# First attention: later weights held until the first key weight is in, TensorE's first products reordered, the second key group taken out by ScalarE

## The chip, the cores and the metric

One Trainium2 chip, all eight NeuronCores. Every core runs the same program. The metric is the device time of one execution in microseconds on the slowest core; a kernel's time is the median of several executions.

## The reference, cut to what matters

Four residual blocks follow each other on an activation `x` of 256 tokens x 256 features for each batch row: attention, feed-forward, attention, feed-forward. The change touches only the first.

```python
x = x + _L0_xattn_ref(_layernorm(x, axis=-1), ctx_2048, ctx_2048, mask_BxS2_if1, w_q, w_k, w_v, w_o, b_o)
x = x + _L0_ffn_ref(_layernorm(x, axis=-1), w1, w2, w3)      # ternary weights, int8-like activations
x = x + _L1_xattn_ref(_layernorm(x, axis=-1), ctx_2048, ...) # 16 heads of 128
x = x + _L1_ffn_ref(_layernorm(x, axis=-1), ...)             # 8 experts of rank 64
# _L0_xattn_ref: 32 query heads of 8 in 8 groups, one key and value head for each group
q = (Q @ w_q.T).reshape(B, S, G, HG, HD)
k = (K @ w_k.T).reshape(B, S, G, HD)
v = (V @ w_v.T).reshape(B, S, G, HD)
scores = jnp.einsum('bnghd,bmgd->bnghm', q, k) / scale       # then key mask, causal mask, softmax
out = jnp.einsum('bnghm,bmgd->bnghd', attn, v).reshape(B, S, D)
return out @ w_o.T + b_o
```

## The kernel before

The kernel is a chain of blocks, one for each part of the reference, each written as one instruction stream for each engine with semaphores between them. The first, `first_attention` (L229), runs from 0 to about 64 us and is where all edits lie. Names as in the code:

- **Loads.** SyncE (SP, L273 to L290) issues, in this order: `X` (the activations), `wk`, `wv` (key and value weights of the first attention, one semaphore `s_wk` for both), two mask rows, then without a wait the weights of everything later: `WVC`, `WKC`, `w12`, `w3`, `WK`, `WV`, `WQ`, tables, `WO`, `WA`, `WG`. ScalarE's own queue (L342 to L346) issues `CT` (the context, transposed), `wq`, `cols` (per-row scales and biases), `wo`, `bo`. GpSimd's issues the small `tri` and `mask1`.
- **Keys.** TensorE warms up with nine products on zeros (`keep_warm`, L85), waits for `CT` and for both `wk` and `wv`, and forms the keys (L516), which ScalarE (L352) and VectorE (L422 to L426) take apart into three bf16 terms, `kp`. VectorE first writes the mask's row of `kp` (L418), so the mask load stands before L422 in its order. TensorE turns the normalised `x` (L522).
- **Stacks.** With 0/1 matrices (`pick_k`, `pick_q`) TensorE lays the terms out for bf16 products: `stack_keys(0)` and `(1)` (L528) give groups 0,1 and 2,3 in banks 4 and 5, and VectorE's `keys(0)` and `keys(1)` (L431) take them out into `Km` with a scale and a bias for each row. The query product (L559), the value product (L563) and `stack_queries` (L534, the `JOBS`) follow; ScalarE takes the stacked queries out into `Qt` (L367).
- **Loop over eight groups** (L634 on). For group g TensorE writes three score tiles into banks 4 and 5 in turn (`maxima`, L576 to L581), VectorE reduces each to its maximum (L463), TensorE turns the maxima (L592), VectorE writes them into `Qt` (`rows`, L476), TensorE forms the scores again, transposed (L601 to L608), ScalarE exponentiates them (L388). Beside this, ScalarE sums |w12| in its first four steps (L394, after `in_w12`), and VectorE sums |w3| in the first two: in its order L484 for g = 0 stands behind the three reductions of group 0 and ahead of those of group 1, and waits for `w3` to have landed (L483).
- **GpSimd** prepares the 0/1 matrices, writes `CTS` (the context in two bf16 halves, L335, L337) and then splits every loaded weight in place, in the order of the loads (L826).

The order of the work around the change is written out by hand. `p.X`, `CT` and `wq` are 256 KB each with rows of 1 KB, `wk` and `wv` 64 KB each with rows of 256 bytes.

Of the kernel before, what the change touches and what calls it, by code (L numbers as in the profile page):

```python
# [228 lines left out]
def first_attention(p):  # L229
# [13 lines left out]
    with ExitStack() as c:  # L243
# [20 lines left out]
        bank = [p.pair[i // 2][:, i % 2 * 512:(i % 2 + 1) * 512] for i in range(8)]  # L264
        (s_x, s_ct, s_wk, s_wq, s_wo, s_m, s_cols, s_eng, s_zero, s_pick, s_var, s_sd, s_xn, s_dch, s_tr, s_xT, s_v, s_va, s_k, s_khi, s_kp, s_q, s_qhi, s_qp,
         s_valid, s_st, s_sk, s_kk, s_aq, s_cts, s_a, s_fa, s_nt, s_mr, s_s, s_e, s_pv, s_ot, s_t, s_ao, s_aoT, s_aot, s_y, s_xr, s_tern, s_abs, s_warm, s_tot) = \
            p.sems(c, "x0 ct0 wk0 wq0 wo0 m0 cols0 eng0 zero0 pick0 var0 sd0 xn0 dch0 tr0 xT0 v0 va0 k0 khi0 kp0 q0 qhi0 qp0 "
                      "valid0 st0 sk0 kk0 aq0 cts0 a0 fa0 nt0 mr0 s0 e0 pv0 ot0 t0 ao0 aoT0 aot0 y0 xr0 tern0 abs0 warm0 tot0")
        p.spent = range(s_x.num, s_tot.num + 1)

        with nc.Block() as block:
            @block.sync
            def _(sp):  # L273
                sp.dma_start(p.X[:, :, :], a["x"].rearrange("(t p) d -> p t d", p=P)).then_inc(s_x, 16)
                sp.dma_start(wk[:, :, :], a["wk0T"].rearrange("(k p) n -> p k n", p=P)).then_inc(s_wk, 16)
                sp.dma_start(wv[:, :, :], a["wv0T"].rearrange("(k p) n -> p k n", p=P)).then_inc(s_wk, 16)
                sp.dma_start(mask_i[:, :], a["mask_tok"]).then_inc(s_m, 16)
                sp.dma_start(mask_r[KR:KR + 1, :], a["mask_row"]).then_inc(s_m, 16)
                load_weights(p, sp, "WVC WKC")
                sp.dma_start(p.w12, a["w12T"].rearrange("(k p) n -> p k n", p=P)).then_inc(p.loaded["w12"], 16)  # L280
                sp.dma_start(p.w3, a["w3T"].rearrange("(k p) n -> p k n", p=P)).then_inc(p.loaded["w3"], 16)
                load_weights(p, sp, "WK WV WQ")
                sp.dma_start(p.ropeK[:, :, :], a["ropeK"]).then_inc(p.loaded["rope"], 16)
# [9 lines left out]
            def _(g):  # L293
# [112 lines left out]
            def _(v):  # L406
# [103 lines left out]
            def _(pe):  # L510
                pe.wait_ge(s_warm, 1)
                keep_warm(p, pe, bank[7][:, :], 9)
                pe.wait_ge(s_ct, 16)
                pe.wait_ge(s_wk, 32)
                for k in range(KD):
# [24 lines left out]
                def stacks(step):  # L540
                    nonlocal jobs
                    for kind, i in JOBS[step]:
# [1239 lines left out]
```

## Time and profile before

| | us |
|---|---|
| median of 3 runs | 210.61 |
| lowest, highest | 208.14, 211.41 |
| the profiled execution | 209.9 |
| its span on the slowest core (core 7) | 208.1 |
| spans of the eight cores | 203.4 to 208.1 |

The profile is of one execution. A span runs from the first to the last instruction of a core; 1.8 us of the profiled execution's time lie outside the longest one. Times of the trace count from the span's start. PE is TensorE (PEld its weight loads), ACT ScalarE, DVE VectorE, POOL GpSimd, SP SyncE.

### The profile page before, as it was taken

To read this page: it belongs to the slowest core of one execution; us is meant where nothing else is said; L and a number is where in the kernel's file an instruction comes from. 1 tells how busy PE (TensorE), PEld (TensorE's weight loads), DVE (VectorE), ACT (ScalarE), POOL (GpSimd) and SP (SyncE) were. 2 spreads that over 40 slices of the span, in tenths; PEclk is the share of its full clock that TensorE was granted. 3 is DMA by queue.
4 is the path that set the end of the run, shared out by engine and by line. 5 is a ranking of instruction groups with operands and counts; after the bars stand their busy time and mean duration, and the time that the engine had idled before them with its cause. 6 is when DMAs were issued, how large, how long until landed. Compare 5 with 4: busy or idle time off the path is not lost.

```text
span 208.1 us, 3873 instructions; the slowest of 8 cores (203.4 to 208.1 us)
## 1 busy us (share of the span) xinstructions
PE 185.0 (89%) x1516; PEld 132.3 (64%) x1516; DVE 139.7 (67%) x316; ACT 95.9 (46%) x197; POOL 91.3 (44%) x105
## 2 busy tenths in 40 slices
PE   7269699999899889759899988999899999999994
PEld 2158367655456644329793456777776997888872
DVE  4349787875794757876995658758564772865673
ACT  2011479955635621513537556564537474322220
POOL 8996066759400400300068999999970000000000
PEclk9757999999999958999996999999999999999999
DMA  5999999992000000039999100000000000000000
GB/s 113 245 287 302 320 297 298 298 306 95 2 3 0 0 0 0 3 83 260 298 304 335 61 3 0 3 0 0 3 2 0 3 3 0 0 3 2 3 0 25
DMA packets 11608, 20.61 MB, mean 99 GB/s; under 512 B 1732, under 2 KB 7494, under 8 KB 11334
## 3 DMA queue, kind: packets, MB, share of 16 engines
q1 hardware_dynamic: 10374, 19.48, 30.6%
q10 hardware_dynamic: 928, 0.79, 1.5%
q0 software_dynamic: 288, 0.10, 0.5%
q8 instruction: 12, 0.20, 0.4%
q14 instruction: 6, 0.05, 0.1%
HBM read 20.33 MB, written 0.13 MB: 98 GB/s over the span
## 4 chain that ended last, share of the span: by engine, by line
PE 38%; DVE 9%; ACT 7%; issue 2%; DVEq 0%
PE d L1652 9%; PE d L1667 4%; PE c L1271 3%; PE c L1246 3%; ACT E L1016 3%; PE c L1303 3%; PE d L1601 2%; DVE ropeT L1117 2%; PE d L1587 1%; PE c L1258 1%; PE d L85 1%; ACT ropeT L1024 1%; PE d L1661 1%; PE c L1225 1%; PE c L1290 1%
## 5 line engine op out<-in xcount | busy, mean ns | idle before, releaser
L826 POOL TENSOR_TENSOR kv_room<-kv_room 128x512 bf16<-128x512 f32 x6 | 6.6, 1118 | 46.6 <-DVE kv_room L1093 17.0
L463 DVE TENSOR_REDUCE NM<-pair 128x2 bf16<-128x512 f32 (+1 forms) x24 | 15.8, 687 | 5.2 <-PE pair L578 3.1
L1652 PE MATMUL d<-zm,WB 128*128 128x256 bf16 x168 | 19.3, 273 | 0.0
L1652 PEld LDWEIGHTS d<-zm,WB 128*128 128x128 bf16 x168 | 16.3, 98 | 1.9
L1016 ACT ACTIVATE E<-c,bias,rq 128x512 f32<-128x512 f32 x16 | 12.3, 774 | 5.5 <-DVE bias L1108 5.5
L1246 PE MATMUL c<-kv_room,QT 128*128 128x512 bf16 x48 | 14.6, 423 | 0.1
L1117 DVE TENSOR_TENSOR ropeT<-c,ropeT 128x512 bf16<-128x512 f32 x16 | 10.7, 684 | 5.6 <-ACT ropeT L1024 5.6
L826 POOL TENSOR_TENSOR WB<-WB 128x448 bf16<-128x448 f32 x16 | 14.3, 937 | 0.0
L1024 ACT ACTIVATE ropeT<-c 128x512 bf16<-128x512 f32 x16 | 9.2, 598 | 9.4 <-PE c L1258 9.4
L79 ACT ACT_TABLE_LOAD x8 | 10.3, 1283 | 3.5 <-issue 3.4
L1103 DVE TENSOR_REDUCE nm<-c 128x1 f32<-128x512 f32 x16 | 10.6, 681 | 1.5 <-PE c L1247 1.5
L1271 PE MATMUL c<-kv_room,ropeT 128*128 128x128 bf16 x144 | 10.1, 218 | 1.2 <-DVE ropeT L1117 1.2
L1271 PEld LDWEIGHTS c<-kv_room,ropeT 128*128 128x128 bf16 x144 | 8.9, 96 | 2.8 <-DVE ropeT L1117 1.8
L85 PE MATMUL pair<-warm 128*128 128x512 bf16 x31 | 9.1, 441 | 1.3 <-POOL warm L294 1.3
L1667 PE MATMUL d<-WQ,WDA 128*128 128x256 bf16 x84 | 10.3, 273 | 0.0
L1258 PE MATMUL c<-identf,E 128*128 128x128 f32 x64 | 9.1, 273 | 0.0
L388 ACT ACTIVATE kv_room<-pair 128x512 f32<-128x512 f32 x15 | 8.0, 618 | 2.5 <-PE pair L602 2.5
L1667 PEld LDWEIGHTS d<-WQ,WDA 128*128 128x128 bf16 x84 | 8.1, 98 | 1.2 <-DVE WQ L1544 0.2
L826 POOL TENSOR_TENSOR WO<-WO 128x4096 bf16<-128x4096 f32 x1 | 7.0, 7017 | 3.8 <-DMA WO<-WO_in 3.8
L826 POOL TENSOR_TENSOR WQ<-WQ 128x4096 bf16<-128x4096 f32 x1 | 7.0, 7017 | 3.5 <-DMA WQ<-WQ_in 3.5
L476 DVE CAST Qt<-pair 2x512 bf16<-2x512 f32 x8 | 5.6, 697 | 3.9 <-PE pair L592 3.8
L1246 PEld LDWEIGHTS c<-kv_room,QT 128*128 128x128 bf16 x48 | 4.9, 106 | 4.8 <-issue 1.3
(310 smaller groups left out, 477.3 us busy)
## 6 DMA issues: line engine op xcount, KB each, us to landing
WB<-WB_in SPq DMA_DIRECT2D x1, 3584.0 KB, 17.6
WQ<-WQ_in SPq DMA_DIRECT2D x1, 2048.0 KB, 16.2
WO<-WO_in SPq DMA_DIRECT2D x1, 2048.0 KB, 21.7
WG<-WG_in SPq DMA_DIRECT2D x1, 1792.0 KB, 16.5
WDA<-WDA_in SPq DMA_DIRECT2D x1, 1792.0 KB, 25.0
raw<-w12T_in SPq DMA_DIRECT2D x1, 1408.0 KB, 15.9
WA<-WA_in SPq DMA_DIRECT2D x1, 1024.0 KB, 23.8
WD<-WD_in SPq DMA_DIRECT2D x1, 896.0 KB, 20.4
```

The lines of the kernel that those rows point to most:

```text
L85: pe.matmul(out, p.warm[:, 0:P], p.warm[:, :], start=True, stop=True)
L463: v.tensor_reduce(out, src, AX.X, ALU.max, negate=True).then_inc(s_fa, 1)
L826: return g.tensor_tensor(half(words, 1), words_f32(words), half(words, 0), ALU.subtract)
L1016: act.activation(E[:, u % 2, h, :], Sb(h)[:, :], ACT.Exp, bias=bias[:, u % 2, h:h + 1], scale=rq[:, 1, REP1 * u + h:REP1 * u + h + 1], acc ...
L1024: act.activation(PTs[:, i % 4, 0, :], turned(u, k)[:, :], ACT.Copy).then_inc(s_phi, 1)
L1103: ch.add(v.tensor_reduce(nm[:, u % 2, h:h + 1], Sb(h)[:, :], AX.X, ALU.max, negate=True))
L1117: v.tensor_tensor(PTs[:, i % 4, 1, :], turned(u, k)[:, :], PTs[:, i % 4, 0, :], ALU.subtract).then_inc(s_plo, 1)
L1246: pe.matmul(Sb(h)[:, :], half(QT[:, REP1 * u + h, :, :], x), half(p.KT[:, u, :, :], y), start=(i == 0), stop=False)
L1258: mm = pe.transpose(turned(u, k)[:, h * P:(h + 1) * P], E[:, u % 2, h, k * P:(k + 1) * P], p.identf[:, :])
L1271: mm = pe.matmul(bank[6][:, h * P:(h + 1) * P], PTs[:, i % 4, x, h * P:(h + 1) * P], half(p.V[:, k, u * HD1:(u + 1) * HD1, :], y), start=( ...
L1652: mm = pe.matmul(lora(m, w), half(p.WB[:, w, t, m * P:(m + 1) * P, :], x), zm[:, y, w, t, :], start=(i == 0), stop=(i == 3 * ET1 - 1))
L1667: mm = pe.matmul(ranks(t), half(p.WDA[:, m, t * P:(t + 1) * P, :], x), HW[:, y, m, :], start=(m == 0 and i == 0), stop=(m == MT1 - 1 and i ...
```

## The change

The weights of everything later are issued only after `wk` has landed. `wk` and `wv` move from SP's queue to ACT's, `wq` from ACT's to SP's, `wo` and `bo` from ACT's to SP's behind `WK WV`; the two mask rows swap places. `wv` gets its own semaphore. TensorE's warm-up grows from 9 to 15 products; its value product moves from behind the query product to ahead of `stack_keys(0)`, `stack_keys(1)` moves from ahead of the query product to behind it, and the waits ahead of the loop are split (value matrices only from s = 2). `keys(1)` is taken from VectorE; ScalarE does it with two activations of the same form. GpSimd's `CTS` waits for both halves of the query terms.

```diff
             def _(sp):
                 sp.dma_start(p.X[:, :, :], ...).then_inc(s_x, 16)
-                sp.dma_start(wk[:, :, :], ...).then_inc(s_wk, 16)
-                sp.dma_start(wv[:, :, :], ...).then_inc(s_wk, 16)
+                sp.dma_start(wq[:, :, :], ...).then_inc(s_wq, 16)
+                sp.dma_start(mask_r[KR:KR + 1, :], a["mask_row"]).then_inc(s_m, 16)
                 sp.dma_start(mask_i[:, :], a["mask_tok"]).then_inc(s_m, 16)
-                sp.dma_start(mask_r[KR:KR + 1, :], a["mask_row"]).then_inc(s_m, 16)
+                sp.wait_ge(s_wk, 16)
                 load_weights(p, sp, "WVC WKC")
                 sp.dma_start(p.w12, ...).then_inc(p.loaded["w12"], 16)
                 sp.dma_start(p.w3, ...).then_inc(p.loaded["w3"], 16)
-                load_weights(p, sp, "WK WV WQ")
+                load_weights(p, sp, "WK WV")
+                sp.dma_start(wo[:, :, :], ...).then_inc(s_wo, 16)
+                sp.dma_start(bo[:, :], a["bo0"]).then_inc(s_wo, 16)
+                load_weights(p, sp, "WQ")
...
             def _(g):
                 g.wait_ge(s_ct, 16)
+                g.wait_ge(s_qp, 6)
                 g.tensor_copy(p.CTS[:, 0, :, :], CT[:, :, :]).then_inc(s_cts, 1)
...
             def _(act):
                 act.dma_start(CT[:, :, :], ...).then_inc(s_ct, 16)
-                act.dma_start(wq[:, :, :], ...).then_inc(s_wq, 16)
+                act.dma_start(wk[:, :, :], ...).then_inc(s_wk, 16)
                 act.dma_start(cols[:, :], a["cols"]).then_inc(s_cols, 16)
-                act.dma_start(wo[:, :, :], ...).then_inc(s_wo, 16)
-                act.dma_start(bo[:, :], a["bo0"]).then_inc(s_wo, 16)
+                act.dma_start(wv[:, :, :], ...).then_inc(s_wv, 16)
...
                 act.wait_ge(s_cols, 16)
+                act.wait_ge(s_sk, 2)
+                for e in range(2):
+                    act.activation(Km[:, e, 2:4, :], bank[5][0:ROWS, :].rearrange("p (g n) -> p g n", g=2), ACT.Identity,
+                                   scale=cols[:, e:e + 1], bias=cols[:, 2 + e:3 + e]).then_inc(s_ka, 1)
...
             def _(v):
                 keys(0)
-                keys(1)
...
             def _(pe):
                 pe.wait_ge(s_warm, 1)
-                keep_warm(p, pe, bank[7][:, :], 9)
+                keep_warm(p, pe, bank[7][:, :], 15)
                 pe.wait_ge(s_ct, 16)
-                pe.wait_ge(s_wk, 32)
+                pe.wait_ge(s_wk, 16)
...
+                pe.wait_ge(s_wv, 16)
+                for t in range(TB):
+                    for k in range(KD):
+                        mm = pe.matmul(bank[0][:, t * KR:(t + 1) * KR], CT[:, k, t * P:(t + 1) * P], wv[:, k, :], ...)
+                mm.then_inc(s_v, 1)
                 pe.wait_ge(s_pick, 2 * len(TERMS0) + 1)
                 pe.wait_ge(s_kp, 3)
                 pe.wait_ge(s_valid, 4)
-                for b in range(2):
-                    stack_keys(b, bank[4 + b], s_sk)
+                stack_keys(0, bank[4], s_sk)
                 pe.wait_ge(s_wq, 16)
                 pe.wait_ge(s_xT, 1)
                 for h in range(2):
                     for k in range(KD):
                         mm = pe.matmul(bank[3 - h][:, 0:S], wq[:, k, h * P:(h + 1) * P], xT[:, k, :], ...)
                     mm.then_inc(s_q, 1)
-                for t in range(TB):
-                    for k in range(KD):
-                        mm = pe.matmul(bank[0][:, t * KR:(t + 1) * KR], CT[:, k, t * P:(t + 1) * P], wv[:, k, :], ...)
-                mm.then_inc(s_v, 1)
+                stack_keys(1, bank[5], s_sk)
                 pe.wait_ge(s_qp, 3)
                 stacks(0)
...
-                pe.wait_ge(s_kk, 2 * 2)
-                pe.wait_ge(s_va, 1)
                 for s in range(G0 + 2):
+                    if s == 0:
+                        pe.wait_ge(s_kk, 2)
+                        pe.wait_ge(s_ka, 2)
+                    if s == 2:
+                        pe.wait_ge(s_va, 1)
```

## Rows read from the trace of the kernel before

**Rows 1.** The page: the span in 40 slices of 5.2 us (core 7).
```profile
PEclk9757999999999958999996999999999999999999
```
**Rows 2.** Timeline of PE, core 7, the first 21 us (start, us, what, idle before).
```profile
1.33 3.71 PE L85 MATMUL pair<-warm 128*128 128x512 bf16 x9 [1.33 <-POOL warm L294]
8.93 1.94 PE L516 MATMUL pair<-CT,wk 128*64 128x256 f32 x4 [3.89 <-DMA wv<-wv0T_in]
...
13.48 2.77 PE L528 MATMUL pair<-kp,pick_words 65*99 65x256 bf16 x12 [1.56 <-DVE kp L426]
16.04 2.99 PE L559 MATMUL pair<-xT,wq 128*128 128x256 f32 x8
```
**Rows 3.** Timeline of DVE, core 7, up to the second set of maxima.
```profile
11.28 0.28 DVE L418 TENSOR_SCALAR kp<-mask_r 1x256 bf16<-1x256 int32 x1 [3.65 <-DMA mask_r<-mask_row_in]
...
11.67 0.41 DVE L422 TENSOR_TENSOR kr<-pair,kp 64x256 f32<-64x256 f32 x1
...
15.08 2.97 DVE L431 TENSOR_SCALAR Km<-pair,cols 99x512 bf16<-99x512 f32 x4 [1.70 <-PE pair L528]
...
22.12 1.98 DVE L463 TENSOR_REDUCE NM<-pair 128x4 bf16<-128x512 f32 x3 [1.07 <-PE pair L578]
24.37 0.95 DVE L484 TENSOR_REDUCE asum<-raw 128x1 f32<-128x768 f32 x1 [0.27 <-DMA raw<-w3T_in]
```
**Rows 4.** Timeline of ACT, core 7.
```profile
17.99 0.38 ACT L357 ACTIVATE qp<-pair 128x256 bf16<-128x256 f32 x1 [5.44 <-PE pair L559]
...
20.66 1.28 ACT L367 ACTIVATE Qt<-pair,cols 99x512 bf16<-99x512 f32 x2 [1.21 <-PE pair L534]
...
27.83 0.78 ACT L369 ACTIVATE Km<-pair,cols 99x512 bf16<-99x512 f32 x1
```
**Rows 5.** Timeline of SP's queue, core 7: the first issue behind the new wait.
```profile
3.21 0.39 SPq L181 DMA_DIRECT2D WVC<-WVC_in  x1
```
**Rows 6.** DMA issues, core 7: KB, us from issue to landing.
```profile
raw<-w3T_in SPq DMA_DIRECT2D x1, 768.0 KB, 16.9
...
wk<-wk0T_in SPq DMA_DIRECT2D x1, 64.0 KB, 5.3
```
**Rows 7.** Windows of core 7: stretch, busy PE, PEld, DVE, ACT, POOL, PEclk, DMA share, GB/s.
```profile
1.00:2.00 1.00, 0.67 (x2) 0.28 (x3) 0.93 (x1) 0.00 (x0) 1.00 (x7) 1.00 0.02 5
...
2.00:24.37 22.37, 16.18 (x73) 10.95 (x72) 12.94 (x31) 5.10 (x10) 16.30 (x37) 0.77 0.95 271
...
8.93:18.00 9.07, 7.50 (x25) 5.58 (x26) 4.92 (x9) 0.98 (x3) 8.84 (x17) 0.50 0.98 288
27.00:45.00 18.00, 17.42 (x136) 11.78 (x137) 14.09 (x22) 16.80 (x31) 10.58 (x4) 1.00 0.98 299
```
**Rows 8.** Core 3: the window up to its w3's landing, the first sum of w3, GpSimd in the next block.
```profile
2.00:20.07 18.07, 13.39 (x50) 8.76 (x49) 11.62 (x24) 3.53 (x7) 16.08 (x37) 1.00 0.98 275
...
23.80 0.94 DVE L484 TENSOR_REDUCE asum<-raw 128x1 f32<-128x768 f32 x1
...
67.58 2.20 POOL L826 TENSOR_TENSOR kv_room<-kv_room 128x512 bf16<-128x512 f32 x2 [15.09 <-POOLq L271]
```
**Rows 9.** Core 0: the first sum of w3, and GpSimd in the next block.
```profile
27.15 0.94 DVE L484 TENSOR_REDUCE asum<-raw 128x1 f32<-128x768 f32 x1
...
70.94 1.04 POOL L826 TENSOR_TENSOR kv_room<-kv_room 128x512 bf16<-128x512 f32 x1 [17.00 <-POOLq L271]
```
**Rows 10.** Timeline of PE, core 4: two groups of products at the high clock.
```profile
14.21 1.48 PE L528 MATMUL pair<-kp,pick_words 65*99 65x256 bf16 x12 [1.69 <-issue]
15.53 1.89 PE L559 MATMUL pair<-xT,wq 128*128 128x256 f32 x8
```
**Rows 11.** Timeline of POOL, core 7: the split of the third weight.
```profile
25.76 1.90 POOL L826 TENSOR_TENSOR WK<-WK 128x1024 bf16<-128x1024 f32 x1 [6.72 <-DMA WK<-WK_in]
```
**Rows 12.** Timeline of PE, core 7: the first products of the feed-forward.
```profile
74.11 4.88 PE L796 MATMUL pair<-W,hqT 128*128 128x512 bf16 x16 [0.52 <-DVE hqT L751]
```
**Rows 13.** Timeline of PE, core 3: the same products at the high clock.
```profile
73.34 2.56 PE L796 MATMUL pair<-W,hqT 128*128 128x512 bf16 x16 [0.52 <-DVE hqT L751]
```

More of the change, by code:

```diff
@@ L264, in first_attention @@
         bank = [p.pair[i // 2][:, i % 2 * 512:(i % 2 + 1) * 512] for i in range(8)]
[L265 to L268, printed above, removed]
+        (s_x, s_ct, s_wk, s_wv, s_wq, s_wo, s_m, s_cols, s_eng, s_zero, s_pick, s_var, s_sd, s_xn, s_dch, s_tr, s_xT, s_v, s_va, s_k, s_khi, s_kp, s_q, s_qhi, s_qp,
+         s_valid, s_st, s_sk, s_kk, s_ka, s_aq, s_cts, s_a, s_fa, s_nt, s_mr, s_s, s_e, s_pv, s_ot, s_t, s_ao, s_aoT, s_aot, s_y, s_xr, s_tern, s_abs, s_warm, s_tot) = \
+            p.sems(c, "x0 ct0 wk0 wv0 wq0 wo0 m0 cols0 eng0 zero0 pick0 var0 sd0 xn0 dch0 tr0 xT0 v0 va0 k0 khi0 kp0 q0 qhi0 qp0 "
+                      "valid0 st0 sk0 kk0 ka0 aq0 cts0 a0 fa0 nt0 mr0 s0 e0 pv0 ot0 t0 ao0 aoT0 aot0 y0 xr0 tern0 abs0 warm0 tot0")
         p.spent = range(s_x.num, s_tot.num + 1)
@@ L274, in _ @@
                 sp.dma_start(p.X[:, :, :], a["x"].rearrange("(t p) d -> p t d", p=P)).then_inc(s_x, 16)
-                sp.dma_start(wk[:, :, :], a["wk0T"].rearrange("(k p) n -> p k n", p=P)).then_inc(s_wk, 16)
-                sp.dma_start(wv[:, :, :], a["wv0T"].rearrange("(k p) n -> p k n", p=P)).then_inc(s_wk, 16)
+                sp.dma_start(wq[:, :, :], a["wq0T"].rearrange("(k p) n -> p k n", p=P)).then_inc(s_wq, 16)
+                sp.dma_start(mask_r[KR:KR + 1, :], a["mask_row"]).then_inc(s_m, 16)
                 sp.dma_start(mask_i[:, :], a["mask_tok"]).then_inc(s_m, 16)
-                sp.dma_start(mask_r[KR:KR + 1, :], a["mask_row"]).then_inc(s_m, 16)
+                sp.wait_ge(s_wk, 16)
                 load_weights(p, sp, "WVC WKC")
@@ L281, in _ @@
                 sp.dma_start(p.w3, a["w3T"].rearrange("(k p) n -> p k n", p=P)).then_inc(p.loaded["w3"], 16)
-                load_weights(p, sp, "WK WV WQ")
+                load_weights(p, sp, "WK WV")
+                sp.dma_start(wo[:, :, :], a["wo0T"].rearrange("(k p) n -> p k n", p=P)).then_inc(s_wo, 16)
+                sp.dma_start(bo[:, :], a["bo0"]).then_inc(s_wo, 16)
+                load_weights(p, sp, "WQ")
                 sp.dma_start(p.ropeK[:, :, :], a["ropeK"]).then_inc(p.loaded["rope"], 16)
@@ L342, in _ @@
                 act.dma_start(CT[:, :, :], a["ctxT"].rearrange("(k p) n -> p k n", p=P)).then_inc(s_ct, 16)
-                act.dma_start(wq[:, :, :], a["wq0T"].rearrange("(k p) n -> p k n", p=P)).then_inc(s_wq, 16)
+                act.dma_start(wk[:, :, :], a["wk0T"].rearrange("(k p) n -> p k n", p=P)).then_inc(s_wk, 16)
                 act.dma_start(cols[:, :], a["cols"]).then_inc(s_cols, 16)
-                act.dma_start(wo[:, :, :], a["wo0T"].rearrange("(k p) n -> p k n", p=P)).then_inc(s_wo, 16)
-                act.dma_start(bo[:, :], a["bo0"]).then_inc(s_wo, 16)
+                act.dma_start(wv[:, :, :], a["wv0T"].rearrange("(k p) n -> p k n", p=P)).then_inc(s_wv, 16)
                 act.wait_ge(s_eng, 3)
@@ L548, in stacks @@
                         jobs += 1
+                pe.wait_ge(s_wv, 16)
+                for t in range(TB):
+                    for k in range(KD):
+                        mm = pe.matmul(bank[0][:, t * KR:(t + 1) * KR], CT[:, k, t * P:(t + 1) * P], wv[:, k, :], start=(k == 0), stop=(k == KD - 1))
+                mm.then_inc(s_v, 1)
                 pe.wait_ge(s_pick, 2 * len(TERMS0) + 1)
@@ L560, in _ @@
                     mm.then_inc(s_q, 1)
-                for t in range(TB):
-                    for k in range(KD):
-                        mm = pe.matmul(bank[0][:, t * KR:(t + 1) * KR], CT[:, k, t * P:(t + 1) * P], wv[:, k, :], start=(k == 0), stop=(k == KD - 1))
-                mm.then_inc(s_v, 1)
+                stack_keys(1, bank[5], s_sk)
                 pe.wait_ge(s_qp, 3)
```

## The prediction

> **What bounds the kernel now.** I began with the page's slices, where TensorE's clock is at half in part of the first four (digits 7, 5, 7 behind the 9) and full in nearly all the rest [rows 1]. The change lies in that beginning, so I read the timelines of the slowest core, core 7, from 0 to 28 us. TensorE ends its warm-up at 5.04, stands 3.89 us until `wv` has landed at 8.93, and then works at the low clock (0.50, 1.2 GHz) up to 18 [rows 2, 7]. From there one chain runs: key product 1.94, ScalarE's copy, VectorE's three steps from 11.67 (behind the mask row, which waited 3.65 for its load), key stacks 2.77, query product 2.99, ScalarE's first `Qt` at 20.66, first maxima at 22.12 [rows 2 to 4]. Then comes what I hold to be the hinge: the sum of |w3| stands in VectorE's order between the maxima of group 0 and of group 1, and on core 7 it began at 24.37 because `w3` landed then, 0.27 after VectorE was free [rows 3]. So two chains, one of computing (24.10) and one of loading (24.37), meet there.
>
> Does time won there reach the end? Core 0 begins that sum at 27.15, core 3 at 23.80, 3.35 later; GpSimd's first job of the next block is at 70.94 and 67.58, 3.36 later [rows 8, 9]. One for one. The loop in between is held by ScalarE and TensorE, busy 16.80 and 17.42 of 18 us from 27 to 45 [rows 7], and nothing in the diff shortens that.
>
> **The change part by part.** Sums are for core 7 of the profiled execution.
>
> *Start of the key product.* It needs the end of the warm-up and `wk`. Nine warm-up products take 3.71, so 0.41 each [rows 2]; fifteen end at 1.33 + 6.2 = 7.5, or at 5.04 + 6 x 0.21 = 6.3 if the last six run at twice the pace. `wk` is issued at nearly the same time as before and lands 5.3 later, about 6.6 [rows 6]; it now follows `CT` rather than `X`, of the same size. Start 6.6 to 7.5 instead of 8.93. The product costs 1.94 at the low clock, about 1.0 at the high one (core 4's key stacks took 1.48 where core 7's took 2.77, a factor 0.53 [rows 2, 10]). With the copy (0.38, as for `qp` [rows 4]) the keys are out at 8.0 to 9.9.
>
> *The mask row* landed at 11.28 behind 1152 KB of first loads (four of 256, two of 64). `wo` is taken out from among them, 896 are left: (11.28 - 2.0) x 896 / 1152 = 7.2, so 9.2 if these loads set its time; with 0.28 and a gap VectorE's L422 can start at 9.6. So it starts at 9.6 to 9.9, not 11.67. To the first stack it took 13.48 - 11.67 = 1.81 [rows 2, 3]: 11.4 to 11.7.
>
> *TensorE's order.* Half the key stacks 0.74 to 1.4, query product 1.89 to 2.99, the other half 0.74 to 1.4 [rows 2, 10]: 14.8 to 17.5. The value product, moved ahead of the stacks, fits in TensorE's wait for `kp` (9.5 to 11.4). VectorE loses half of 2.97, 1.5 us [rows 3]; its `keys(0)` lies beside the query product. ScalarE takes on 2 x 0.78 (the same form in the loop [rows 4]), having idled 5.44 ahead of `qp` before; but this now stands in its order ahead of the first `Qt`: 16.4 to 19.1. First `Qt` 0.64: 17.0 to 19.7. First tile 0.6 (21.49 is where ScalarE's 0.64 ended before, 22.12 the reduction), three maxima 1.98: **VectorE free at 19.6 to 22.3**, 1.8 to 4.5 earlier than 24.10. If the cover over ScalarE's new work were gone it would cost 1.6; the range holds that.
>
> *The load of w3.* Up to and with `w3`, 4352 KB (4.46 MB) are queued. By 24.37 the DMA had moved 22.37 x 271 = 6.06 MB [rows 7]: 1.6 MB that stand behind `w3` overtook part of it, 5.3 us at 300 GB/s. On core 3 it is 18.07 x 275 = 4.97 MB by 20.07, so 0.5 MB or 1.7 us [rows 8]. The lag is there by 11.28 on core 7, when the mask row, behind 1152 KB, landed.
> The Trainium skill ("DMA: Bandwidth & Descriptors", "Why a DMA increments its semaphore by 16 and not by 1") says that a DMA runs on up to 16 engines that end independently and counts as landed only with the last. By that the lag is that of the slowest share, and the average hides it; the rows agree in that far more had moved than was queued ahead.
> With the hold, `WVC` is issued at about 6.6 instead of 3.21 [rows 5]. The first issue (0.75) had bytes moving from 2.0 (5 GB/s up to then [rows 7]), so the stream resumes near 7.9; 3200 KB (3.28 MB) at 0.30 MB/us is 10.9: the average share is in at 18.8. Adding a lag of 1.7 to 5.3: 20.5 to 24.1, middle 22.3. A second way: without `wo` the first loads shrink by 256 of 1152, 2.06 us of the 9.28 that they took; 24.37 - 2.06 = 22.3. I take **22.3**. Ends: 20.5, and, if the whole queue moves by the issue's 3.4 us less `wo`'s 0.26 MB (0.9 us), 24.37 + 2.5 = 26.9.
>
> *Nothing, with its cover.* GpSimd's `CTS` (about 1.7 us) and two splits now wait for the query terms; it idled 6.72 ahead of the third split [rows 11], enough for some 3 us of delay, and `CTS` is read near 59 us. `wo`, `bo` behind `WV` land near 28, are read after 60. The values are asked for at s = 2 only, and are ready before that. Behind SP's new wait queues everything later, but only `w12` and `w3` have a reader within 25 us.
>
> *Sum.* The w3 sum starts at the later of 22.3 and 19.6 to 22.3: 22.3 instead of 24.37, 2.1 us earlier. 209.9 - 2.1 = **207.8**. The profiled execution lies 0.7 under the median of the runs shown (210.61, range 208.14 to 211.41). Other cores were held by computing (core 0 at 27.15) and gain more, 3 to 5 us; in runs in which one of them ends last the gain is nearer 3, so I set 207.8 against the median too.
>
> **The rivals.**
> *A: computing decides, w3 is in time.* If the hold lets all shares start level, `w3` lands near core 3's lag, 20.5, and the sum starts at 20.3 to 20.5: 4.0 earlier, **205.9**. For it: core 3 shows the small lag, and the slow shares fell behind among the small first loads. Against it: the slow shares may still be at those loads when `WVC` comes.
> *B: w3 lands when it did* (24.1 to 24.4): **209.9**, and two or three us of won compute turn into a wait on VectorE.
> *C: the other side, the hold reaches w3.* Place: VectorE's wait for `w3` ahead of group 1. Price: landing at 26.9, 2.5 later than 24.37: **212.4**. It decides once `w3` lands after 24.37, that is when the gap in the stream costs more than `wo`'s 0.9 us and the smaller lag give. For it: the stream ran at a share of 0.95 from 2.0 to 24.37 [rows 7], so little idle time is there to absorb a gap. Against it: until 8.93 the queues were still at the first loads, so the issue at 3.21 was early by some 4 us.
> *D: TensorE's clock falls in the new stall.* TensorE would have its tiles of group 1 written by about 19.5 and stand until VectorE frees one, 22.3 + 0.95 + 0.65 = 23.9: 4.4 us. It stood 3.89 before 8.93 and then showed 0.50 for 9 us [rows 2, 7]. Price by the feed-forward, where the same products took 4.88 at 0.50 on core 7 and 2.56 on core 3: 2.3 us [rows 12, 13], so 207.8 + 2.3 = **210.1**. Against it: ScalarE and VectorE share the loop's bound there.
> The Trainium skill ("TensorE: Matmul & The Clock Gate", "What's actually happening") has the throttled clock as the default that activity lifts; by this rule the longer warm-up pays only while work follows it closely, and a new idle stretch can take it back. Rows 2 and 7 agree for the first stretch.
>
> **How the numbers follow.** Forecast (w3 at 22.3) 0.40; A 0.24; B 0.10; C 0.14; D 0.12. The range that holds 8 in 10 reaches from within A, 204.4 (a sum that starts at 19.6 gives 205.1, and a core whose lag is small as well some less), to short of C, 211.8. Faster by over 2% means below 206.4: most of A and the lower part of the forecast, 0.32. Slower by over 2% is above 214.8, beyond even C: 0.04, for C and D together. Within 2%: 0.64. Two per cent, 4.2 us, is about what a measurement of this kernel can tell from no change.
>
> **What would show each step.** The key product starts at 6.5 to 7.5, at the high clock. VectorE's L422 starts near 9.7; if near 11.3, the mask row stayed late. ScalarE's two new activations lie at 15 to 19. The w3 sum has an idle time put down to the DMA of `w3` of 0.5 to 2.5 us: with none, A holds; with more than 3, B or C. The window from 20 to 30 shows 0.50 if D holds. The distance from the w3 sum to the end of the span stays at 183.7 on core 7 (180 to 184 on all). The prediction is wrong if `w3` lands later than 24.4 or earlier than 20.5, or if the loop itself changes its pace.

## The result, and the profile after

The changed kernel takes 210.84 us (median of 20 runs) beside 209.5 us for the kernel before on the same chips: ratio 1.008, 95% interval 1.006 to 1.010. The forecast was 207.8 us: faster where it came out slower. The profiled execution of after took 211.69 us, its slowest core, 7 again, 209.9. Of three kernels below (e2, f2, p3) the profile is of an execution in which some cores ran a few per cent slower than the others; the ratios leave such executions out. The page's slices of core 7 (5.2 us each), the first DMA line from before, the rest from after:

```profile
GB/s 113 245 287 302 320 297 298 298 306 95 2 3 0 0 0 0 3 83 260 298 304 335 61 3 0 3 0 0 3 2 0 3 3 0 0 3 2 3 0 25
...
PEclk9999859999999976999999999999999999999999
...
GB/s 112 70 270 275 300 352 284 288 298 290 3 3 0 0 0 0 3 0 258 294 328 382 67 3 0 0 3 0 3 2 0 3 3 0 0 3 2 3 0 25
```

The clock is full where it was half [rows 1], and dips in slices five and six instead; the second slice of the DMA moves 70 GB/s instead of 245. The timeline of PE, core 7 (start, length, what, idle before):

```profile
1.33 4.90 PE L85 MATMUL pair<-warm 128*128 128x512 bf16 x15 [1.33 <-POOL warm L297]
8.07 1.05 PE L521 MATMUL pair<-CT,wk 128*64 128x256 f32 x4 [1.84 <-DMA wk<-wk0T_in]
...
11.36 0.83 PE L533 MATMUL pair<-kp,pick_words 65*99 65x256 bf16 x6 [0.67 <-POOL pick L332]
12.03 1.89 PE L568 MATMUL pair<-xT,wq 128*128 128x256 f32 x8
...
27.52 0.61 PE L586 MATMUL pair<-Km,Qt 99*128 99x512 bf16 x1 [7.36 <-DVE NM L468]
27.92 0.42 PE L587 MATMUL pair<-tri,identb 128*128 128x256 bf16 x1
28.14 1.49 PE L539 MATMUL pair<-qp,pick_words 128*99 128x256 bf16 x6
```

and of DVE, same core:

```profile
9.11 0.28 DVE L425 TENSOR_SCALAR kp<-mask_r 1x256 bf16<-1x256 int32 x1
...
17.49 1.98 DVE L468 TENSOR_REDUCE NM<-pair 128x4 bf16<-128x512 f32 x3 [1.13 <-PE pair L584]
25.92 0.95 DVE L489 TENSOR_REDUCE asum<-raw 128x1 f32<-128x768 f32 x1 [6.44 <-DMA raw<-w3T_in]
26.79 1.28 DVE L468 TENSOR_REDUCE NM<-pair 128x4 bf16<-128x512 f32 x2
28.38 0.69 DVE L468 TENSOR_REDUCE NM<-pair 128x2 bf16<-128x512 f32 x1 [0.32 <-PE pair L587]
31.37 0.70 DVE L481 CAST Qt<-pair 2x512 bf16<-2x512 f32 x1 [2.29 <-PE pair L598]
```

The first `rows` of before, for comparison:

```profile
28.05 0.70 DVE L476 CAST Qt<-pair 2x512 bf16<-2x512 f32 x1 [0.84 <-PE pair L592]
```

Three things stand there, against [rows 2, 3]. The computing chain is faster than before: query product 1.89 instead of 2.99, first maxima at 17.49 instead of 22.12. All of it, 4.6 us, ends in front of the sum of |w3|: VectorE waits 6.44 us for `w3`, which is in at 25.92 instead of 24.37. And behind the wait TensorE, idle for 7.36 us, works at the low clock (0.61 for a score product, 1.49 for six query stacks), so the first `rows` comes 5.45 us behind the sum; before it was 3.68 (24.37 to 28.05). Landing 1.55 later and 1.8 of slow products put the loop 3.3 us behind, at 31.37.

Where the load went is in the windows of core 7 (length, then PE, PEld, DVE, ACT, POOL busy, granted clock, DMA share, GB/s):

```profile
6.00:8.00 2.00, 0.23 (x2) 0.00 (x0) 1.00 (x4) 0.29 (x1) 2.00 (x9) 1.00 0.54 100
8.00:9.00 1.00, 0.93 (x4) 0.47 (x4) 0.92 (x3) 0.01 (x1) 1.00 (x5) 1.00 0.01 2
9.00:10.00 1.00, 0.89 (x9) 0.81 (x8) 0.94 (x4) 0.49 (x2) 1.00 (x2) 1.00 0.00 0
10.00:11.00 1.00, 0.69 (x7) 0.55 (x5) 0.91 (x4) 0.48 (x1) 0.85 (x4) 1.00 0.04 8
11.00:12.00 1.00, 0.64 (x6) 0.67 (x7) 0.26 (x1) 0.00 (x0) 1.00 (x4) 1.00 0.76 254
12.00:20.00 8.00, 6.78 (x46) 4.99 (x44) 5.91 (x13) 3.95 (x7) 5.09 (x10) 1.00 1.00 290
```

and in SP's timeline:

```profile
7.95 0.37 SPq L181 DMA_DIRECT2D WVC<-WVC_in  x1
```

`WVC` is issued at 7.95, as `wk` lands (before 3.21 [rows 5]); next to nothing moves until about 11 (0 to 8 GB/s from 9 to 11). This core's DMA engines stand for 3 us with most of 20.6 MB still to bring. By issue and latency (the DMA view of each core) `w3` is in at 20.2 to 25.9, mean 22.9 over the eight cores; before it was 20.1 to 24.6, mean 22.9. So the hold cost what the moved `wo` gave back, and the latest core, which makes the time, got the worse of it.

The other cores show why the mean stands still. Core 6, the neighbour of core 7, and core 7 itself:

```profile
8.00:10.00 2.00, 1.18 (x12) 1.07 (x11) 1.54 (x4) 0.60 (x1) 2.00 (x7) 1.00 1.03 343
8.00:10.00 2.00, 1.83 (x12) 1.27 (x12) 1.86 (x6) 0.50 (x3) 2.00 (x6) 1.00 0.00 1
```

`WVC` is issued at 6.0 to 6.75 on cores 0, 2, 4 and 6, and there more than 40 GB/s move again 0.9 to 1.3 us later (read in windows of 0.25 us); on 1, 3, 5 and 7 it is issued at 7.45 to 7.95, and that takes 2.3 to 3.05 us. From 8 to 10 the first four cores move 307 to 372 GB/s, the others 0 to 24, where in before all eight move 248 to 306. `w3` is in at 20.2 to 21.9 on the first four and at 23.7 to 25.9 on the others, 3.5 to 5.4 apart in each pair (0 and 1, 2 and 3, 4 and 5, 6 and 7), where before has 0.9 to 2.4. The time shows the same: over the executions behind the ratio the mean core's span is 205.8 us in after, and 205.5 to 206.1 in four sets of before, but the slowest core's is 209.1 against 207.2 to 208.1, and two neighbours differ by 3.9 against 1.0 to 1.4. By these spans after is slower because its cores lie further apart, not because its mean core is late.

### The profile page after: what moved, and what is told of

It reads as the page before. It is cut to its first block, busy times and chain, and to the rows that moved or that the text cites. A ratio compares the mean times of both kernels' runs of the same rounds, so it can differ in the third digit from the quotient of the medians.

```text
span 209.9 us, 3886 instructions; the slowest of 8 cores (200.1 to 209.9 us)
## 1 busy us (share of the span) xinstructions
PE 182.9 (87%) x1522; PEld 131.5 (63%) x1522; DVE 138.2 (66%) x314; ACT 97.6 (46%) x199; POOL 91.2 (43%) x105
## 4 chain that ended last, share of the span: by engine, by line
PE 37%; DVE 9%; ACT 7%; issue 2%; DVEq 0%
PE d L1661 9%; PE d L1676 4%; PE c L1280 3%; ACT E L1025 3%; PE c L1312 3%; PE c L1255 2%; PE d L1610 2%; DVE ropeT L1126 2%; PE d L1596 1%; PE c L1267 1%; PE d L85 1%; PE d L1670 1%; ACT ropeT L1033 1%; PE c L1234 1%; PE c L1299 1%
## 5 line engine op out<-in xcount | busy, mean ns | idle before, releaser
L586 PE MATMUL pair<-Km,Qt 99*128 99x512 bf16 x16 | 6.3, 394 | 8.2 <-DVE NM L468 8.2
L1255 PE MATMUL c<-kv_room,QT 128*128 128x512 bf16 x48 | 13.0, 388 | 0.1
L85 PE MATMUL pair<-warm 128*128 128x512 bf16 x37 | 10.3, 428 | 1.3 <-POOL warm L297 1.3
L374 ACT ACTIVATE Qt<-pair,cols 99x512 bf16<-99x512 f32 x8 | 5.6, 710 | 9.8 <-PE pair L539 9.8
## 6 DMA issues: line engine op xcount, KB each, us to landing
WQ<-WQ_in SPq DMA_DIRECT2D x1, 2048.0 KB, 17.4
WA<-WA_in SPq DMA_DIRECT2D x1, 1024.0 KB, 23.4
```

The source lines that it names most:

```text
L85: pe.matmul(out, p.warm[:, 0:P], p.warm[:, :], start=True, stop=True)
L1255: pe.matmul(Sb(h)[:, :], half(QT[:, REP1 * u + h, :, :], x), half(p.KT[:, u, :, :], y), start=(i == 0), stop=False)
```

## The experiments

All ratios are to the kernel before, with the 95% interval. Means over the eight cores of each profiled execution (us): start of the first maxima; idle time ahead of the w3 sum; `w3` in (issue plus latency); last `rows` of the loop; GpSimd's first job of the next block.

| kernel | maxima | idle | w3 in (latest) | last rows | next block | ratio |
|---|---|---|---|---|---|---|
| before | 22.9 | 0.0 | 22.9 (24.6) | 53.5 | 69.0 | 1 |
| after | 16.8 | 4.1 | 22.9 (25.9) | 53.1 | 68.9 | 1.008 |
| e1, no hold | 20.3 | 0.5 | 21.9 (23.9) | 51.6 | 68.1 | 0.995 |
| e4, warm products in the stall | 16.8 | 4.3 | 23.1 (25.4) | 52.1 | 68.5 | 1.007 |
| p1, load lists of before | 20.4 | 1.0 | 23.2 (25.0) | 52.3 | 68.4 | 0.995 |
| p4, before + hold | 22.6 | 0.1 | 23.1 (24.6) | 53.3 | 68.8 | 1.002 |
| p3, w12 and w3 first | 16.5 | 0.9 | 18.7 (21.5) | 48.6 | 68.6 | 1.003 |
| h1, no hold, no CTS wait | 22.6 | 0.0 | 21.7 (23.8) | 53.3 | 68.9 | 0.998 |
| h2, before + hold + CTS wait | 20.8 | 1.2 | 23.7 (25.6) | 53.1 | 69.6 | 1.008 |
| h3, hold on X | 16.8 | 2.5 | 21.3 (23.6) | 51.5 | 68.0 | 0.997 |
| e2, w3 sums later | 16.7 | 0 | 23.2 (25.9) | 48.1 | 69.1 | 1.010 |
| e3, both sums later | 16.6 | 0 | 23.5 (26.1) | 47.4 | 69.6 | 1.014 |
| f1, e3 + splits behind | 16.8 | 0 | 23.4 (25.4) | 47.5 | 67.8 | 1.003 |
| f2, e3 + WA split behind | 16.9 | 0 | 22.9 (26.1) | 47.7 | 65.9 | 0.995 |
| f4, before + sums later, splits behind | 22.7 | 0 | 22.6 (24.3) | 53.4 | 73.8 | 1.035 |
| g1, f2 without hold | 19.5 | 0 | 21.2 (23.0) | 50.3 | 66.2 | 0.993 |
| g2, p1 + sums later, WA behind | 20.6 | 0 | 22.2 (24.0) | 51.4 | 66.9 | 0.993 |

### The hold and the wait for w3

**e1** takes the hold out: 0.995 (0.991 to 0.999).

```diff
-                sp.wait_ge(s_wk, 16)
```

> The changed kernel without SP's wait for wk, all else as changed. Theory 1 (the hold delays w3, and the longer stall of TensorE behind it drops its clock): WVC is issued near 3.5 instead of 7.95 on the slowest core, w3 lands at 21.5 to 23.5 instead of 25.9, VectorE's idle time ahead of the w3 sum falls from 6.4 to 2 to 4 us, TensorE's clock falls on fewer cores; 206.5 to 209 us, 0.980 to 0.995 of the kernel before. Rival (the new order of the first loads, or the wk that now stands behind CT on ACT's queue, makes w3 late): w3 still lands at 25 or later and the time stays at 210.5 to 211.5.

The DMA no longer stands; `w3` is in 1 us earlier on the mean, 2 on the latest core, and the idle time goes from 4.1 to 0.5. But the first loads now share the DMA with the later ones, `wk` lands up to 9.7, and the first maxima come 3.5 later than with the hold. Within the changed kernel the hold costs 2.8 us ((1.0083 - 0.9948) x 209.5): it is the part that loses. The spread falls with it: neighbours differ by 1.9 us in span, in after by 3.9.

**p1** is the computing part alone: load lists as before, but a semaphore each for `wk` and `wv`. 0.995 (0.991 to 0.998).

```diff
-                sp.dma_start(wq[:, :, :], ...).then_inc(s_wq, 16)
-                sp.dma_start(mask_r[KR:KR + 1, :], a["mask_row"]).then_inc(s_m, 16)
+                sp.dma_start(wk[:, :, :], ...).then_inc(s_wk, 16)
+                sp.dma_start(wv[:, :, :], ...).then_inc(s_wv, 16)
...
-                sp.wait_ge(s_wk, 16)
...
```

> The change without its loads: all load lists as in the kernel before (wk and wv each with its semaphore), with the 15 warm-up products, the new order of TensorE, ScalarE's second key group, the later CTS and the split waits. Theory 1: the key product starts when wk lands (near 6.5) instead of wv (8.93), the mask row lands at 11.3 as before, first maxima near 19 to 20, the w3 sum at 22.5 to 24.4 when w3 lands as before, TensorE's stall is 2 to 4 us: 208 to 210 us, 0.990 to 1.002. Rival (the new orders cost something by themselves, so the change's loss is not in the loads): 210.5 to 212.

The same time as e1, though `w3` is in 1.3 later on the mean; what the place of `wo` gives to `w3` doesn't show in the time.

**p4** is the other half: before, with SP waiting for `wk` and `wv` ahead of `WVC`. 1.002 (0.998 to 1.006).

```diff
+                sp.wait_ge(s_wk, 32)
                 load_weights(p, sp, "WVC WKC")
```

> The kernel before, with the hold alone: SyncE waits for wk and wv (both needed, s_wk 32, in at about 9 us) ahead of WVC's issue. Nothing is computed in another order. Theory (the hold is what puts w3 late: the DMA engines run dry and the whole later queue moves by the delay of the issue less the slack of the first loads): WVC is issued at 8 to 9 instead of 3.2, 5 to 6 us later; w3 lands 2.5 to 5 us later on the cores whose loads were last, so the w3 sum begins at 26.5 to 29 on most cores with 2 to 5 us of idle time ahead of it, ratio to before 1.010 to 1.025. Rival (the issue before was early by 4 us and costs nothing; my forecast's second way): w3 sum at 24 to 25.5, ratio 0.997 to 1.004.

My theory missed: `WVC` went out at 6.9 to 8.6 and `w3` came only 0.2 later on the mean. `wo` is still among the first loads here, so these lasted until about 8, and the issue came close to their end: on core 7 `WVC`, issued at 7.46, moved bytes from 8.5, 158 GB/s from 8 to 9.5 where after had 1. Over the eight cores the rate was under 40 GB/s for 1.2 us on the mean (4 to 13, in windows of 0.25 us), in after for 2.2; and the first maxima came only 0.3 earlier, so nobody waited. Yet `wk` and `wv` were in earlier and the key product began at 7.4 to 8.7 (before 8.3 to 11.8). What held the rest is the subject of h1 and h2: on core 7 two of VectorE's steps on `qp` took 1.55 and 2.00 us.

**h3** lets SP wait for `X` instead of `wk`: 0.997 (0.994 to 1.001), `w3` 1.6 earlier on the mean.

```diff
-                sp.wait_ge(s_wk, 16)
+                sp.wait_ge(s_x, 16)
```

> The changed kernel with the hold on X, which lands 1.3 to 2.1 us ahead of wk, instead of on wk. Theory (the hold's cost is the gap in the DMA between the last of the first loads and the first bytes of WVC, 3 us on core 7): the gap shrinks by 1.3 to 2 us, w3 lands 0.5 to 1.5 us earlier (mean over the cores 21.9 to 22.4 instead of 22.9, latest 24 to 25 instead of 25.9), ratio to before 0.997 to 1.004, between the changed kernel (1.008) and that without the hold (0.995). Rival (what counts is only that a hold stands there, for instance by the order in which the cores' loads meet): w3 as in the changed kernel, ratio 1.006 to 1.010.

The gap it is: the rate is under 40 GB/s for 0.7 us on the mean instead of 2.2, `WVC` goes out at 4.1 to 7.3 instead of 6.0 to 8.0, the first maxima stay at 16.8, and 1.1 of the 1.35% that separate after from e1 are gone.

**e4** puts 20 warm-up products into PE's stall ahead of group 1: 1.007 (1.003 to 1.010).

```diff
                         maxima(s, (0, 1))
+                    if s == 1:
+                        keep_warm(p, pe, bank[1][:, :], 20)
```

> The changed kernel with 20 more warm-up products on zeros (4.3 us at the high clock) in TensorE's stream between the second tile and the third tile of group 1, where it stands idle for 7.4 us on the slowest core. The load is as late as before. Theory 1: the clock does not fall on the cores whose stall is up to some 7 us, VectorE's way from the first w3 sum to the first rows shrinks from 5.45 to near 3.7 us, and 1 to 2.5 us of the time come back: 208.3 to 210 us, 0.993 to 1.002. Rival (the clock costs nothing because ScalarE bounds the loop, the late w3 is all): 210.5 to 211.5, as the changed kernel.

PE and DVE, core 7:

```profile
20.00 4.48 PE L85 MATMUL pair<-warm 128*128 128x512 bf16 x20
26.49 0.39 PE L586 MATMUL pair<-Km,Qt 99*128 99x512 bf16 x1 [2.02 <-DVE NM L468]
26.72 0.27 PE L587 MATMUL pair<-tri,identb 128*128 128x256 bf16 x1
26.83 0.82 PE L539 MATMUL pair<-qp,pick_words 128*99 128x256 bf16 x6
```
```profile
24.89 0.95 DVE L489 TENSOR_REDUCE asum<-raw 128x1 f32<-128x768 f32 x1 [5.42 <-DMA raw<-w3T_in]
...
28.57 0.70 DVE L481 CAST Qt<-pair 2x512 bf16<-2x512 f32 x1 [0.84 <-PE pair L598]
...
55.41 2.84 DVE L496 TENSOR_SCALAR mean<-mean 128x3 f32<-128x3 f32 x1
```

Sum to `rows` is 3.68 again: the slow clock was 1.8 us of core 7 (on core 3 it stayed, with 5.23). But hardly any of it reaches the end: the time is the rival's, though not for the rival's reason. On core 7 the last line says where it went: a step on three numbers for each partition took 2.84 us; before it took 0.17 on seven cores. Core 1 paid 2.38 there, the other six 0.17 to 0.71.

### GpSimd behind the wait that I priced at nothing

**h1** is e1 without GpSimd's new wait: 0.998 (0.995 to 1.002).

```diff
-                g.wait_ge(s_qp, 6)
                 g.tensor_copy(p.CTS[:, 0, :, :], CT[:, :, :]).then_inc(s_cts, 1)
```

> The changed kernel without the hold and without GpSimd's wait for the query terms ahead of CTS. Theory (GpSimd's CTS steps and its first two splits, 5.5 us in a row from about 13.2 to 19, shut out VectorE's two steps that write qp, and the wait of the change is what keeps them apart): on the cores on which the query product is ready early, a step of VectorE on qp takes 1.5 to 2 us instead of 0.29 or 0.43 and ends when a split ends, qp is complete at 19.5 to 20.3 on every core, the first maxima come at 21.5 to 22.5 at the earliest, and the ratio to before rises from 0.995 to 0.998 to 1.003. Rival (the wait is only tidiness, as I priced it at nothing): the steps keep 0.29 and 0.43, first maxima at 17.4 to 22.4 as without the hold alone, ratio 0.993 to 0.997.

Timeline of core 5, GpSimd and VectorE:

```profile
15.23 1.89 POOL L833 TENSOR_TENSOR WVC<-WVC 128x1024 bf16<-128x1024 f32 x1
...
15.73 1.54 DVE L445 CAST qp<-qr 128x256 bf16<-128x256 f32 x1
17.08 1.94 POOL L833 TENSOR_TENSOR WKC<-WKC 128x1024 bf16<-128x1024 f32 x1
17.30 2.00 DVE L447 TENSOR_TENSOR qp<-qr,qp 128x256 bf16<-128x256 f32 x1
```

In after these two steps take 0.29 and 0.43 on nearly all cores. Here the first ends 0.15 us after the first split, the second 0.28 after the second. The first maxima fall back to 22.6, where before has them: GpSimd's row of `CTS` and splits up to 19 is a floor under the computing chain, and the wait on `s_qp` takes it away. The Trainium skill ("SBUF — State Buffer", "Who interferes with whom") says that VectorE and GpSimd share a port pair as an exclusive lock, for VectorE's casts and scalar steps in their two-port modes and for two inputs out of SBUF, and that the later one stands until the whole instruction of the other is over; the runs agree, with 1.54 for 0.29 and 2.00 for 0.43.

**h2** adds that wait to p4: 1.008 (1.004 to 1.011).

```diff
                 g.wait_ge(s_ct, 16)
+                g.wait_ge(s_qp, 6)
```

> The kernel before with the hold (SyncE waits for wk and wv) and with GpSimd's wait for the query terms ahead of CTS. With the hold alone the keys came 1 us earlier, but VectorE's qp steps took 1.55 and 2.00 us and the query stacks stood at 19.2 on all cores. Theory (GpSimd's splits took that second and more): the steps take 0.29 and 0.43, qp is complete at 16.5 to 18.5, the first maxima come at 19.5 to 21.5 instead of 22 to 23.1, and VectorE then waits for w3 (in at 21 to 24.6) on most cores; ratio to before 0.995 to 1.003. Rival (GpSimd doesn't matter): stacks stay at 19.2, first maxima at 22 to 23, ratio 1.000 to 1.004.

The two steps take 0.29 and 0.43 on all cores and the maxima come 1.8 earlier than in p4, as the theory said; but the time is worse than its range. `w3` is now waited for on seven cores, and DVE of core 6 shows after's pattern:

```profile
25.61 0.95 DVE L486 TENSOR_REDUCE asum<-raw 128x1 f32<-128x768 f32 x1 [2.65 <-DMA raw<-w3T_in]
...
30.83 0.70 DVE L478 CAST Qt<-pair 2x512 bf16<-2x512 f32 x1 [2.29 <-PE pair L594]
```

Behind this wait TensorE's clock falls as in after: its six query stacks take 1.49 us, and `rows` comes 5.22 behind the sum. So the hold alone is harmless (p4) and faster computing alone is too (p1, with the change's new orders), and together they lose even without the new orders. GpSimd's wait alone on the kernel before was not run.

### The second bound

**e2** moves the two sums of |w3| to groups 3 and 4; **e3** moves ScalarE's sums of |w12| by two steps as well. 1.010 (1.006 to 1.014) and 1.014 (1.009 to 1.019).

```diff
-                    if g < 2:
+                    if 3 <= g < 5:
...
-                    if s < len(ABS):
+                    if 2 <= s < 2 + len(ABS):
```

> The changed kernel with VectorE's two sums of |w3| moved from groups 0 and 1 to groups 3 and 4. Theory 1: the stall of 6.4 us is gone, the loop follows the first maxima at 17.5; what is next is ScalarE's sum of |w12| in its first step (w12 lands near 21.3, 1.2 us late for it now), so the loop starts 3 to 4.5 us earlier than in the kernel before, and TensorE's clock stays at 2.4 GHz: 204.5 to 207.5 us, 0.975 to 0.990. Rival (the time is lost elsewhere: in the loop itself, in the blocks behind, in the loads' contention): 209 to 211.

> As e2, and ScalarE's four sums of |w12| moved from its steps 0 to 3 to its steps 2 to 5. Theory 1: no reader of w12 or w3 within the first 25 us, so the whole gain of the computing chain (first maxima 4.6 us earlier) reaches the end: 203.5 to 206 us, 0.970 to 0.983. If ScalarE bounds the loop in steps 4 and 5, where the sums of w12 now lie beside those of w3, 0.3 to 1 us less. Rival as in e2: 209 to 211.

The first hunk is e2's, e3 has both. Every wait for `w3` is gone, the loop ends 5 to 6 us earlier than before, and the time is longer still, outside both expected ranges. Core 4 of e3:

```profile
47.24 7.02 POOL L835 TENSOR_TENSOR WO<-WO 128x4096 bf16<-128x4096 f32 x1 [4.43 <-DMA WO<-WO_in]
48.98 5.29 DVE L496 TENSOR_SCALAR mean<-mean 128x3 f32<-128x3 f32 x1
54.21 3.60 POOL L835 TENSOR_TENSOR WA<-WA 128x2048 bf16<-128x2048 f32 x1
54.52 5.83 DVE L500 TENSOR_SCALAR raw<-raw,inv 128x1408 f32<-128x1408 f32 x3
```

The steps of VectorE that scale the ternary weights of the next block (L496, L500) stand behind GpSimd's splits of `WO` and `WA`: 5.29 us for 0.17, until 54.27, where the `WO` split ends (54.26); then 5.83 for 2.75. In before the last split ended at 52.4 to 55.7 and the steps began at 54.3 to 57.7. Seven cores missed it by 0.3 to 3.7 us; core 4 did not, its step ending with the split at 55.7:

```profile
52.10 3.60 POOL L826 TENSOR_TENSOR WA<-WA 128x2048 bf16<-128x2048 f32 x1
54.35 1.37 DVE L491 TENSOR_SCALAR mean<-mean 128x3 f32<-128x3 f32 x1
```

The split follows the loads, not the loop, so an earlier loop runs into it.

**f1** lets the splits of `WO` and `WA` wait for the ternary steps, **f2** that of `WA` alone (both on e3). 1.003 (1.000 to 1.006) and 0.995 (0.991 to 0.999). f2's edit of GpSimd is shown; f1 has `WO` behind the wait too.

```diff
-                split_weights(p, g, "WVC WKC WK WV WQ WO WA")
+                split_weights(p, g, "WVC WKC WK WV WQ WO")
+                g.wait_ge(s_tern, 12)
+                split_weights(p, g, "WA")
```

> As e3 (the changed kernel with the sums of w12 and w3 moved behind), and GpSimd holds its splits of WO and WA (7.02 and 3.60 us) until VectorE has made the ternary weights. Theory 2, formed on e2 and e3: VectorE's scalar steps ahead of the feed-forward (L496, 0.17 us in the kernel before, 3.4 to 5.3 in e3; L500, 2.75 and 5.83) stand behind GpSimd's split of WO or WA, which reads and writes the same memory; the earlier loop ends inside those splits. Then L496 takes 0.17, L500 2.75 on every core, and from the last rows to the output product it is 11.5 us again instead of 15 to 20. The block then ends when GpSimd does, near 67 instead of 73: 203.5 to 206.5 us, 0.968 to 0.985. Rival (these steps are long for another reason, such as the table or the clock): 212 to 214, as e3.

> As f1, but WO is split when it has landed and only WA waits. Theory 2: on cores where WO lands at 47 VectorE still stands behind its split (L496 3 to 5 us, until about 54), where it lands at 41 it does not; L500 2.75 everywhere. GpSimd ends earlier than in f1. 205 to 209 us, 0.975 to 0.995. Rival: 212 to 214.

With both behind, the steps take 0.17 and 2.75 on all cores, but 10.6 us of splits hold GpSimd until 66 to 68, and f1 misses its range (0.968 to 0.985). With `WA` alone, a core on which the `WO` split began at 40.54 keeps 0.17, two on which it began at 47.89 still pay 4.50 and 5.19; f2 lies at the slow end of its range. **f4** is f1's edit on the kernel before, a control: 1.035 (1.028 to 1.042), slower than its range.

> The kernel before, without the change, with the three edits of f1: sums of w12 and w3 moved behind, WO and WA split behind the ternary weights. Theory: in the kernel before the loop was held by computing on most cores (w3 was 0.27 late on one), and its ternary steps began when GpSimd had just ended, so these edits alone give 0 to 1 us, and GpSimd's later end may take 1 or 2: 208.5 to 211.5, 0.995 to 1.010. If it gives what f1 gives, the change under study has no part in f1's gain.

The splits begin at 62 to 63 there and hold the next block until 73 to 74: the move pays only where the loop is early.

**p3** issues `w12` and `w3` ahead of `WVC` and `WKC`, hold kept: 1.003 (0.999 to 1.007).

> The changed kernel with w12 and w3 issued ahead of WVC and WKC, behind the same hold; 1 MB less is queued ahead of w3. Theory 1 (in the changed kernel the w3 wait alone eats the computing gain): w3 is in 3.5 us earlier, the w3 sum begins at 19.5 to 21.5 on all cores, with under 1 us of idle time ahead of it, PE's stall of 7.4 us becomes 3 to 4 us and the rows of group 0 come at 23.2 to 26 instead of 31.4 on core 7. If the rest followed one for one the ratio to before would be 0.975 to 0.985. Theory 2 (a second bound stands close behind: the ternary steps on DVE wait behind GpSimd's splits of WO and WA, which follow the loads and not the loop): the loop ends 3 to 5 us earlier, DVE's mean scale of the ternary weights takes 1 to 6 us instead of 0.17 on most cores, and the ratio is 0.990 to 1.000.

`w3` in 4.2 earlier, the loop done 4.9 earlier than before (48.6), the next block only 0.4: the steps of L496 and L500 take up to 3.37 and 5.83. Theory 2, though its range was still too fast.

**g1** and **g2** ease both bounds: f2 without the hold, and p1 with f2's edits. 0.993 (0.989 to 0.997) and 0.993 (0.989 to 0.996).

> The changed kernel without the hold, with both sums of absolute values moved two or three steps later in the loop (no wait for w3 ahead of group 1), and GpSimd's WA split put behind the ternary weights. Both bounds that I hold to be the cause are eased at once. Theory (w3 wait first, splits second): no idle time ahead of the w3 sum, rows of group 0 at 21 to 24, the mean scale of the ternary weights 0.17 to 3 us (WO's split alone can stand ahead of it), loop's last rows 46 to 49, ratio to before 0.980 to 0.990, the best so far. Rival (the end of WO's split, set by the DMA bandwidth, is a bound of its own): the mean scale takes 4 to 7 us and the ratio stays at 0.993 to 1.000.

> As the run before, but with the load lists of the kernel before (wk and wv on SyncE, wq and wo on ScalarE, no hold; wk and wv with a semaphore each): the computing part of the change alone, with the sums later and WA's split behind the ternary weights. Theory: as for the run before, ratio 0.980 to 0.992; it differs from it by the place of wo and of the mask row alone, at most 1 us. Rival (WO's split is a bound of its own): 0.993 to 1.000.

The ternary step takes 0.17 on all cores of both, so the rival's ground (the `WO` split) isn't there, though g1's ratio lies at the rival's end and g2's between the two ranges. Both kernels beat before and after, the latter by 1.6%. The mean core is 2.8 us earlier at the next block in g1, the latest only 0.4 (70.5 against 70.9): without the hold the first maxima spread from 17.4 to 23.0, and the latest core makes the time.

## Why the prediction was wrong, point by point

*What bounds.* Right for core 7: computing (24.10) and loading (24.37) met at the w3 sum, and 4.6 us of computing won ended in that wait. On the other seven cores `w3` was in 0.2 to 3.7 us before VectorE came to the sum. "Other cores gain 3 to 5 us" did not hold: GpSimd's first job of the next block starts 0.9 to 4.8 us earlier on cores 0, 2, 4 and 6, 1.3 to 4.3 later on 1, 3, 5 and 7, and 0.1 earlier on the mean.

*Start of the key product*: 8.07, past the 6.6 to 7.5. `wk` behind `CT` needed 6.7 us, not 5.3. *Mask row*: VectorE's L422 (L429 after) started at 9.56, as forecast (9.6 to 9.9), the row no longer being waited for. *VectorE free*: 19.5, just ahead of the 19.6 to 22.3. ScalarE's new pair sat at 14.68 (1.45 us) and cost nothing: the first `Qt` came 1.01 behind the start of the query stacks, before 0.96.

*The load of w3* is the step that failed: 22.3 forecast, 25.9 on core 7, 22.9 on the mean. The term mis-sized is "the stream resumes near 7.9". It resumed near 11: 1.35 us because `wk` landed at 7.95 and not at 6.6, 1.8 because issue to first byte took 3.05 us and not 1.25. 22.3 + 3.1 is 25.4. The lag behind the average share (3.4 here: 11 + 3.28 MB / 0.286 = 22.5, with the mean rate of 11 to 20) was inside my 1.7 to 5.3. The 1.25 us, read from the first issue of the kernel, held on the cores that were issued first in their pair (0.9 to 1.3, and `w3` in at 20.2 to 21.9); it failed on the second ones. I had reckoned one core by itself, and the metric takes the slowest. The second way to 22.3 left the hold out altogether, so that it met the first was chance; e1, which has `wo` moved and no hold, gives 1.0 us on the mean and not 2.06. That the hold reaches `w3` was rival C, priced at 26.9 and 212.4 and given 0.14; its case against, "the issue at 3.21 was early by some 4 us", looked at the first loads' landing and not at what the DMA does between their end and the next byte.

*Rival D* held as well on core 7, at 1.8 instead of 2.3 us, shown by e4; of the ratio e4 gave back only 0.002. I had it as a case beside C; it is a consequence of it. Both together give 209.9 + 1.55 + 1.8 = 213.3, and core 7 is indeed 3.3 behind at its last `rows` (56.32 against 53.00) and at the next block (71.49 against 68.15). 211.7 came because 1.5 returned in the second attention, where before had a granted clock of 0.91 from 105.29 to 125 and after 1.00 in the same stretch; what decided that wasn't tried. By that return the distance from the w3 sum to the end of the span came out at 184.0, beside my 183.7: a sign that I would have read as right, by luck.

*"Nothing, with its cover"* was half right of GpSimd's wait: it costs nothing, but it is worth something. Without it the earliest first maxima come at 21.25 (h1), with it at 17.42 (e1). *"One for one" to the end* holds for a later loop, not for an earlier one: behind it stands the end of GpSimd's splits, which no row in my groups covered. So rival A (205.9) was not to be had by an earlier `w3` alone: with no wait for `w3` at all, e2 and e3 are no faster than after.

*Open*: why the core that is issued second in its pair waits 2.3 to 3.05 us for its first byte, and how much of e2's and e3's loss is the splits alone; a split of `WO` in smaller pieces wasn't tried.

## What to carry to other kernels

A hold on a queue costs the time from its release to the first byte, with the DMA engines empty, and here it drove neighbouring cores apart, which the slowest core pays: release it while earlier transfers still run (h3), not on the landing of the last of them. A gain on a chain that meets another within 0.3 us is worth nothing until the other is moved too; look for the next meeting as well, and at the GpSimd instructions that VectorE's steps will then stand beside. A wait put on GpSimd can be the best part of a change.

## What the hardware showed that I had not expected

- A queue that had run dry took 3.05 us from the issue (7.95) to the window in which bytes moved (11 to 12, 254 GB/s) on core 7.
- VectorE's step on 128x3 took 0.17 us alone and 5.29 us beside a GpSimd split of 7.02 us, ending within 0.01 us of it; in e3 core 4.
- The gap depends on the neighbour's order, not on the core's number. In after cores 0, 2, 4 and 6 were issued first, in f1 cores 1, 2, 5 and 7; in both the first of a pair waited 0.8 to 1.3 us from issue to bytes, the second 2.0 to 3.05. That the neighbour's transfers cause the longer wait was not tested.
- A stall of TensorE of 7.36 us was followed by products at 0.61 for 0.39; with 20 products in it and 2.02 us idle left, they took 0.39.
